# A mixture-of-experts stage whose outputs go to rows of their own, with the scores applied when they are read back

**Profiler page.** One profiled execution on the slowest core, in us unless ns is written; L12 is line 12 of the kernel. 1 busy time (PEld: TensorE's weight loads), 2 busy tenths in 40 slices (PEclk: granted clock), 3 DMA queues, 4 the chain that ended last, 5 costly groups with the idle time before them and its releaser, 6 DMA issues. The chain is left out here.

```text
span 1287.0 us, 18152 instructions
## 1 busy us (share of the span) xinstructions
PE 972.0 (76%) x6733; PEld 731.0 (57%) x6733; DVE 830.0 (64%) x1317; ACT 529.8 (41%) x853; POOL 608.9 (47%) x573
## 2 busy tenths in 40 slices
PE   5999678888799696676765586888876966667762
PEld 4787443433587486666665573344334866666752
DVE  6456788663434777777767255766536787777772
ACT  3343235555333135444444232455540444444441
POOL 2003564300000068888888536011000688888884
PEclk9999769897999869989889885799977699898896
DMA  4100223200000155666667304032002556666663
GB/s 146 42 1 3 50 50 53 33 20 2 5 1 1 47 197 134 160 160 163 148 153 186 62 18 86 6 51 51 6 1 72 174 134 161 161 161 163 151 145 66
DMA packets 57477, 110.20 MB, mean 86 GB/s; under 512 B 14474, under 2 KB 40474, under 8 KB 57372
## 3 DMA queue, kind: packets, MB, share of 16 engines
q1 hardware_dynamic: 28236, 69.71, 17.8%
q0 software_dynamic: 27648, 38.82, 17.4%
q10 hardware_dynamic: 1504, 0.50, 0.2%
HBM read 74.46 MB, written 22.54 MB: 75 GB/s over the span
## 5 line engine op out<-in xcount | busy, mean ns | idle before, releaser
L1021 POOL DMA_INDIRECT sums<-arena x124 | 199.7, 1610 | 57.6 <-issue 33.5
L942 DVE TENSOR_TENSOR wr_lo<-arena,wr_hi 128x1024 fp32r<-128x1024 f32 x62 | 166.9, 2691 | 91.9 <-ACT wr_hi L889 91.8
L1560 DVE TENSOR_REDUCE row_max<-all_banks 128x2 f32<-128x1024 f32 (+2 forms) x192 | 177.2, 952 | 50.3 <-PE all_banks L1675 37.0
L1379 ACT ACTIVATE late_part<-all_banks 128x1024 f32<-128x1024 f32 (+1 forms) x192 | 152.3, 809 | 131.5 <-PE all_banks L1675 83.9
L329 POOL TENSOR_TENSOR rstd<-vareps,half_neg 128x4 f32<-128x4 f32 x12 | 12.5, 1039 | 345.7 <-DVE vareps L312 257.4
L1002 POOL DMA_INDIRECT arena<-xn_rows,arena x124 | 127.7, 1030 | 96.7 <-DVE arena L786 68.1
L389 PE MATMUL all_banks<-xt_hi,wr_hi 128*128 128x256 f32 x496 | 161.9, 327 | 1.2 <-issue 1.2
L389 PE MATMUL all_banks<-xt_lo,wr_hi 128*128 128x256 f32 x496 | 156.1, 315 | 0.0
L389 PE MATMUL all_banks<-xt_hi,wr_lo 128*128 128x256 f32 x496 | 155.4, 313 | 0.0
L824 PE MATMUL all_banks<-ident,arena 128*128 128x128 f32 x248 | 45.2, 312 | 106.6 <-DMA arena<-xn_rows,arena 106.5
L389 PEld LDWEIGHTS all_banks<-xt_hi,wr_hi 128*128 128x128 f32 x496 | 111.9, 226 | 2.0 <-issue 2.0
(11 more groups left out here) (260 smaller groups left out, 2293.4 us busy)
## 6 DMA issues: line engine op xcount, KB each, us to landing
arena<-in_moe_w SPq DMA_DIRECT2D x62, 770.0 KB, 4.3
stacked<-turned_hi POOLq DMA_DIRECT2D x32, 64.0 KB, 3.5
stacked<-turned_hi SPq DMA_DIRECT2D x32, 64.0 KB, 3.1
xn_rows<-xn SPq DMA_DIRECT2D x2, 1024.0 KB, 4.5
sums<-x SPq DMA_DIRECT2D x2, 1024.0 KB, 4.6
arena<-xn_rows,arena POOLq DMA_INDIRECT x124, 4.0
sums<-arena POOLq DMA_INDIRECT x124
late_part<-in_attn_wqkv SPq DMA_DIRECT2D x2, 768.0 KB
```

What stands on the lines that cost most here:

```text
L942: dve.tensor_tensor(weights(j)[1][:, 0:EW], raw[j % 3][:, 0:EW], weights(j)[0][:, 0:EW].bitcast(F32), ALU.subtract)\
L1021: pool.indirect_dma_start(sums, of_half, m_y[j % 3][:, h * D:(h + 1) * D], None, compute_op=ALU.add).then_inc(s["scattered"], 16)
L1379: act.activation(probs[unit % 2][:, 2 * pair:2 * pair + 2, 0:w], rings[ring_of["exp", job]][:, :, 0:w], ACT.Exp, scale=HD ** -0.5).then_in ...
L1560: dve.reduce_max(row_max[:, b, GH * g + 2 * pair:GH * g + 2 * pair + 2, c], rings[ring_of["max", job]][:, :, 0:w], axis=AX_X).then_inc(s[" ...
```

**Old kernel.**

| | before |
|---|---|
| median of 3 runs (lowest to highest) | 1295.78 us (1289.56 to 1299.65) |
| profiled execution: its time, its span | 1288.9 us, 1287.0 us |
| busy in the span: PE, DVE, ACT, POOL | 972.0, 830.0, 529.8, 608.9 us |
| moved by DMA: total, mean | 110.20 MB, 86 GB/s |
| highest rate in one of 40 equal slices of the span | 197 GB/s |
| the two stretches of expert tiles | about 490 to 735 us, and about 1015 to 1270 us |

**Reference program.**

```python
# E = 16 experts, TOP_K = 4, hidden 256, T = 1024 tokens
logits = x @ router_weight.T + router_bias
top_val, top_idx = jax.lax.top_k(logits, TOP_K)
top_val = jax.nn.softmax(top_val, axis=-1)
router_scores = jnp.zeros_like(logits).at[jnp.arange(T)[:, None], top_idx].set(top_val)
gate_up = jnp.einsum('th,ehd->etd', x, gate_up_proj) + gate_up_proj_bias[:, None, :]
gate = jnp.minimum(gate_up[..., ::2], 7.0)
up = jnp.clip(gate_up[..., 1::2], -7.0, 7.0)
glu = gate * jax.nn.sigmoid(gate * 1.702)
out = jnp.einsum('etd,edh->eth', (up + 1.0) * glu, down_proj) + down_proj_bias[:, None, :]
out = (out * router_scores.T[:, :, None]).sum(axis=0)
# in the model: x = x + 0.5 * moe(layernorm(x)); x = x + attn(layernorm(x)); x = x + 0.5 * moe(layernorm(x))
```

**Modification.** The outputs of a tile are no longer added to `sums`. Each slot has a row of its own in `choice_rows` (choice k of token t in row k*1024 + t, padding behind them), a scatter is a plain write, and scatters of different tiles no longer wait for one another; a tile's scatter waits for nothing but the tile. At the end of the stage the four rows of each token, 4 MB in all, are loaded back into buffers of weights that are free then, and VectorE adds them to x with half the score as the factor. The scored down biases are added to x at the end of the stage too. The second matmul of the slots' scores (`slots_pe`) and its one-hot operands are gone. The one-hot operands that are left are made one column at a time. The bias moves from GpSimd to VectorE; the low part of the down weights stays on GpSimd. VectorE computes `hid_lo` ahead of `x_lo`. The copy of the normalised rows that only padding read is gone: padding reads row numbers modulo 1024. The last stage stores the output from x rather than from `sums`. Some more filler matmuls (`keep_busy`) keep TensorE at work, among them three in some steps of the attention `attn1`.

```diff
-        xn_rows, sums = (nc.dram_tensor(n, (T + 2 * P, D), F32, kind="Internal").ap() for n in ("xn_rows", "sums"))
+        xn_rows = nc.dram_tensor("xn_rows", (T, D), F32, kind="Internal").ap()
+        choice_rows = nc.dram_tensor("choice_rows", (TOPK * T + P * (2 * (TOPK * T + E * (2 * P - 1)) // (2 * P)), D), F32, kind="Internal").ap()
...
+        m_part = [w[:].rearrange("p c f -> p (c f)").bitcast(F32).rearrange("p (b d) -> p b d", d=D) for w in (*w1, *w3)]
...
             sp.wait_ge(*s.after("experts", 1))
-            for j in range(3):
-                load(j)
-            sp.wait_ge(*s.after("x_init", 4))
-            sp.dma_start(sums[0:T, :].rearrange("(b p) d -> p b d", p=P), x[:]).then_inc(s["acc_in"], 16)
-            sp.dma_start(sums[T:T + TILE, :].rearrange("(b p) d -> p b d", p=P), x[:, 0:2, :]).then_inc(s["acc_in"], 16)
-            for j in range(3, NT):
+            for j in range(NT):
                 load(j)
             if nxt:
                 attn_loads(sp, nxt[1], nxt[0])
-            sp.wait_ge(*s.after("scattered", 32 * NT))
-            if nxt:
-                for n in range(NHALF):
-                    sp.dma_start(x[:, 4 * n:4 * n + 4, :], sums[n * HALF:(n + 1) * HALF, :].rearrange("(b p) d -> p b d", p=P))\
-                      .then_inc(s[f"x_back{n}"], 16)
+            for i in range(3):
+                sp.wait_ge(*s.after(f"scattered{i}", 32 * len(range(i, NT, 3))))
+            for n in range(NHALF):
+                for k in range(TOPK):
+                    sp.dma_start(m_part[k][:, 4 * n:4 * n + 4, :],
+                                 choice_rows[k * T + n * HALF:k * T + (n + 1) * HALF, :].rearrange("(b p) d -> p b d", p=P))\
+                      .then_inc(s[f"x_back{n}{k // 2}"], 16)
...
         def hots_dve(dve, s):
-            link(dve, "dve", dve.tensor_tensor(hi_hot, bcast(r_count[:, 0:JH], 1, QS), bcast(m_hi_u, 2, JH), ALU.is_equal))
-            dve.tensor_tensor(token_hot.rearrange("p (b k) n -> p b k n", b=TB), hi_ones.rearrange("p (b k) n -> p b k n", b=TB),
-                              bcast(bcast(r_token, 2, TOPK), 3, JH), ALU.mult)
...
             for i in range(4):
-                dve.tensor_tensor(lo_hot[i // 2][:, 8 * (i % 2):8 * (i % 2) + 8, :], bcast(r_count, 1, 8),
-                                  bcast(m_lo_u[:, 8 * i:8 * i + 8], 2, P), ALU.is_equal).then_inc(s["lo_hots"], 1)
+                for q in range(8 * i, 8 * i + 8):
+                    dve.tensor_scalar(token_hot[:, q, :], r_count[:, 0:JH], m_hi[:, q:q + 1], r_token[:, q:q + 1], ALU.is_equal, ALU.mult)
+                    ins = dve.tensor_scalar(lo_hot[q // 16][:, q % 16, :], r_count, m_lo[:, q:q + 1], None, ALU.is_equal)
+                ins.then_inc(s["lo_hots"], 1)
...
+        def add_choices(dve, s, n):
+            if n == 0:
+                dve.wait_ge(*s.after("picked_scores", 1))
+                dve.wait_ge(*s.after("x_init", 4))
+            for k in range(TOPK):
+                if k % 2 == 0:
+                    dve.wait_ge(*s.after(f"x_back{n}{k // 2}", 32))
+                for b in range(4 * n, 4 * n + 4):
+                    q = TOPK * b + k
+                    ins = dve.scalar_tensor_tensor(x[:, b, :], m_part[k][:, b, :], m_score[:, q:q + 1], x[:, b, :], ALU.mult, ALU.add)
+                    if k == TOPK - 1 and b % 2:
+                        ins.then_inc(s["x_done"], 1)
+                if k < TOPK - 1:
+                    link(dve, "dve", ins)
...
         def moe_pe(pe, s, nxt):
...
-                if j == 0:
-                    slots_pe(pe, s)
                 down(j)
+            scores_pe(pe, s)
             if nxt:
-                keep_busy(pe, 0, 24)
+                pe.wait_ge(*s.after("y_done", NT))
+                keep_busy(pe, 5, 40)
                 head_turn_pe(pe, nxt[1], 0)
...
             def y(j):
                 act.wait_ge(*s.after("down", j + 1))
-                act.wait_ge(*s.after("slot_scores", 1))
-                behind(act, s, "scattered", 32 * (j - 2))
-                for h in range(2):
-                    ins = act.activation(m_y[j % 3][:, h * D:(h + 1) * D], banks[4 + j % 2][:, h * D:(h + 1) * D], ACT.Copy,
-                                         scale=m_slot[:, 2 * j + h:2 * j + h + 1])
-                ins.then_inc(s["y_done"], 1)
+                if j >= 3:
+                    act.wait_ge(*s.after(f"scattered{j % 3}", 32 * (j // 3)))
+                act.activation(m_y[j % 3], banks[4 + j % 2][:], ACT.Copy).then_inc(s["y_done"], 1)
...
         def moe_dve(dve, s, nxt):
...
+            def bias(j):
+                raw_landed(dve, s, j)
+                dve.tensor_tensor(m_bias[j % 3], raw[j % 3][:, EW:EW + EB], bias_one[:], ALU.add).then_inc(s["bias"], 1)
...
                 if j + 2 < NT:
+                    bias(j + 2)
                     split_lo(j + 2)
-                    x_lo(j + 2)
                 dve.wait_ge(*s.after("hid_hi", j + 1))
                 behind(dve, s, "down", j - 1)
                 dve.tensor_tensor(hid[j % 2][1][:], m_hid[j % 2], hid[j % 2][0][:].bitcast(F32), ALU.subtract).then_inc(s["hid_lo"], 1)
+                if j + 2 < NT:
+                    x_lo(j + 2)
+            x_init(dve, s)
+            add_choices(dve, s, 0)
...
         def moe_pool(pool, s, nxt):
...
             def scatter(j):
                 pool.wait_ge(*s.after("y_done", j + 1))
-                if j == 0:
-                    pool.wait_ge(*s.after("acc_in", 32))
-                behind(pool, s, "scattered", 32 * j)
                 for h in range(2):
-                    of_half = bass.IndirectOffsetOnAxis(m_token[:, 2 * j + h:2 * j + h + 1], 0)
-                    pool.indirect_dma_start(sums, of_half, m_y[j % 3][:, h * D:(h + 1) * D], None, compute_op=ALU.add).then_inc(s["scattered"], 16)
+                    of_half = bass.IndirectOffsetOnAxis(m_to[:, 2 * j + h:2 * j + h + 1], 0)
+                    pool.indirect_dma_start(choice_rows, of_half, m_y[j % 3][:, h * D:(h + 1) * D], None).then_inc(s[f"scattered{j % 3}"], 16)
...
             for j in range(NT):
-                if j + 2 < NT:
-                    bias(j + 2)
                 if j + 3 < NT:
                     gather(j + 3)
                 if j:
                     scatter(j - 1)
                 if j + 1 < NT:
                     split_down_lo(j + 1)
...
+                if g == GROUPS and (u < 7 or kind == "attn1"):
+                    keep_busy(pe, 0, 3)
...
-            sp.dma_start(out, sums[0:T, :]).then_inc(stored, 16)
+            for i in range(4):
+                sp.wait_ge(*plan[-1][1].after("x_done", i + 1))
+                sp.dma_start(out[2 * P * i:2 * P * (i + 1), :].rearrange("(b p) d -> p b d", p=P), x[:, 2 * i:2 * i + 2, :]).then_inc(stored, 16)
```

More of the change, by code:

```diff
@@ L569, in build @@
         at[0] = 0
-        route = cut(P + TOPK + QS + 32 + TB + JH)
+        route = cut(P + TOPK + QS + 32 + QS + JH)
         raw = [cut(EW + EB + ED) for _ in range(3)]
@@ L595, in build @@
         m_pos, m_score, m_pad = cut(QS), cut(QS), cut(JH)
-        m_slot_lo, m_slot = cut(JH), cut(JH)
-        m_pos_u, m_lo_u, m_hi_u, m_expert, m_token = (cut(n).bitcast(U32) for n in (QS, QS, QS, 32, JH))
-        m_score_hi, m_score_lo = (cut(QS).bitcast(F32R) for _ in range(2))
+        m_lo, m_hi = cut(QS), cut(QS)
+        m_pos_u, m_lo_u, m_hi_u, m_expert, m_to, m_from = (cut(n).bitcast(U32) for n in (QS, QS, QS, 32, JH, JH))
         assert at[0] <= 65 * 256 + 384
-        r_count, r_over, r_pick, r_tile, r_token, r_pad = parts_of(route, P, TOPK, QS, 32, TB, JH)
+        r_count, r_over, r_pick, r_tile, r_token, r_pad = parts_of(route, P, TOPK, QS, 32, QS, JH)
         lo_hot = [w1[i][:].rearrange("p c (q n) -> p (c q) n", n=P) for i in range(2)]
-        token_hot, hi_hot = (w[:].rearrange("p b d -> p (b d)")[:, 0:QS * JH].rearrange("p (q n) -> p q n", n=JH) for w in (w3[0], w2[1]))
-        hi_ones = hi_hot.bitcast(F32)
-        score_hot = [w[:].rearrange("p b d -> p (b d)")[:, 0:QS * JH].rearrange("p (q s n) -> p q s n", s=2, n=JH) for w in (w3[1], w2[0])]
+        token_hot = w3[0][:].rearrange("p b d -> p (b d)")[:, 0:QS * JH].rearrange("p (q n) -> p q n", n=JH)
+        m_part = [w[:].rearrange("p c f -> p (c f)").bitcast(F32).rearrange("p (b d) -> p b d", d=D) for w in (*w1, *w3)]
         xt_flat = [t[:].rearrange("p c t -> p (c t)") for t in (xt_hi, xt_lo)]
@@ L607, in build @@
                                    "w_hi w_lo down_hi down_lo bias".split(), NT)
[L608 to L611, removed]
+        MOE |= dict.fromkeys("logits centred exped masked scored scores_turned picked_scores indexed tokens experts".split(), 1)
+        MOE |= dict(logits_t=NHALF, logits_copied=NHALF, scores_copied=NHALF, ranked=2, lo_hots=4)
+        MOE |= dict(bias_out=4, x_init=4, route_in=16, xn_out=16, x_done=4, x_back00=32, x_back01=32, x_back10=32, x_back11=32)
+        MOE |= {f"scattered{i}": 32 * len(range(i, NT, 3)) for i in range(3)}
```

(96 more changed lines are left out.)

3 lines of the change are left out of this document (removed).

**Forecast.** The prediction took GpSimd to bound the expert tiles before, and VectorE with load and split waits after. Its terms, -93 - 16 + 30 - 10 = -89 us, gave about 1207 us, range 1172 to 1245.

**Outcome.** The kernel now needs 5.6% less time.

The changed kernel takes 1226.99 us, the median of 4 runs (1220.17 to 1238.6), against 1297.72 us before (1289.56 to 1305.68): a ratio of 0.944, 95% interval 0.935 to 0.953. The ratio leaves out the execution at 1238.6 us, which ran slow. The forecast of 1207 us lay 20 us too low.

A forecast was written before the change was run, and what follows sets the result against it.

The forecast's parts named there:

- the engine that sets the pace: Expert tiles before the change: the chain from one scatter to the next runs through GpSimd alone, 8.49 us a tile.
- two plain scatters: GpSimd in each tile: a plain scatter costs about a gather, 0.91 instead of 1.62 us, twice, saving 1.4 us.
- the whole 1.14 us of the bias: GpSimd's chain in each tile: moving the bias away takes its 1.14 us off the chain.
- 5.9 us: GpSimd's need per tile after the change, 8.49 - 1.14 - 1.4, so that it is no longer the slowest.
- hold a tile at 6.9: Tiles after the change: VectorE at 6.6 plus a small bias, and load and split waits, set about 6.9 us.
- not 93: Steady state of both expert stages: 1.6 us won in each of 2 x 29 tiles gives 93 us.
- the scatters' wait for each other: Ends of the stages: last scatters no longer wait for each other's landing, 8 us less per stage.
- 30 us on the reading back: Stage ends: 4.2 MB read back, 27 us at 157 GB/s, then VectorE adds; 18 us more at the end, 12 in the first stage.
- the heads of the stages: Start of each stage: without score operands and the wait for x with its biases, 5 us less each.
- The strongest rival: Plain scatters still cost GpSimd 1.6 us, tiles stay 8.2 us, reads eat the 17 us won: 1296 us; within 1% given 0.05.

**Why the prediction was right, and which of its terms were not.**

The change is 71 us faster (1226.99 against 1297.72 us), because GpSimd, which had no slack in the stretch of expert tiles, needs 7.07 instead of 8.41 us for a tile. The main cause is the plain scatter: with scatters that add put back alone, the changed kernel took 1301.28 us, 74 us more, and all of the gain was gone; a scatter then held GpSimd for 1.62 us instead of 1.03. With the bias put back alone it took 1261.76 us, 35 us more. With scatter, order and bias all undone it took 1325.56 us, so that GpSimd's part is worth 99 us, and the rest of the change costs 29, above all the reading back of the rows (in that kernel's trace the ends of the stages took 30.6 us longer than before).

- The prediction took GpSimd for the engine that sets the pace before. That was right: with GpSimd's instructions as before in the changed kernel a tile took 8.51 us again, whatever else had changed.
- It took 1.4 us a tile for two plain scatters, at the length of a gather. A plain scatter does take what a gather takes, but the 0.91 us read for a gather was only its part on the chain; a whole one took 0.98 to 1.02 us. Measured 1.63 + 1.57 against 1.00 + 1.08 us: 1.1 us.
- It took the whole 1.14 us of the bias off the chain. This step failed. The bias had 512 numbers to add, which takes some 0.2 us undisturbed, and spent most of its time waiting for VectorE's subtraction of 128 x 1024, ending 0.04 us behind it. Taken off GpSimd, it left the wait to the next instruction there, the first gather of a tile, which rose from 1.02 to 1.69 us. Moved alone in the kernel before, the bias gave 0.21 us a tile and 1286.0 us in all, and the gather rose to 1.81. Only beside the plain scatters is the move worth 0.65 us a tile.
- It said that GpSimd would then need 5.9 us and no longer be the slowest, and that VectorE and the waits of loads and splits would hold a tile at 6.9. A tile takes 7.07 us, but GpSimd still sets it: 142.87 us busy, 25.5 us of issue gaps and 1.4 us of waits in 170 us. VectorE holds the tile only by blocking GpSimd: with its subtraction cut to an eighth a tile took 6.50 us. VectorE's 6.6 us a tile before held much waiting for GpSimd, for the subtraction took 2.69 us on the mean then, takes 1.64 in the changed kernel, and 1.22 undisturbed. Two errors met here, and the length of the tile came out nearly right by luck, by way of the wrong engine. Over 58 tiles 1.34 us are 78 us, not 93; these 15 us are the largest part of the 20 us by which the forecast was low.
- It put 16 us on the scatters' wait for each other at the ends of the stages. The size is about that of the waits before, 14.9 us in all. But the order alone is worth less: with it put back among plain scatters, the kernel took 1235.06 us, within the spread of the runs, and the trace shows waits of 2.7 and 3.2 us in the two stages. With the adding put back as well the waits were 9.6 us; what took the rest of the 14.9 us away was not tested.
- It put 30 us on the reading back: 27 us of DMA at 157 GB/s, and adds behind it. The size was right, 27.8 us in the profiled executions (13.9 in each stage, where 12 and 18 were forecast for the first and the last), the mechanism only half: the first pieces were there 5 us after the load of them was issued, and from then on VectorE's adds followed without a gap for 13.5 us, with the rest of the loads underneath.
- It gave 10 us to the heads of the stages, which lose the score operands and the wait for x with its biases. From the first gather to the first scatter 11.4 us were won, but routing lost 5.9 of them, which the prediction had not looked at: in the first stage 64 small instructions for the one-hot operands take VectorE 13.4 us (445.40 to 458.84 us), where six wide ones had taken 9.1 (2.22 + 2.22 + 2.34 + 2.34).

The strongest rival, that a plain scatter costs GpSimd as much as an adding one, is refuted by the records: 1.03 against 1.61 us on the mean of 124.

The Trainium skill, page "SBUF — State Buffer", section "Who interferes with whom", says that a VectorE instruction with two inputs in SBUF contends with a GpSimd instruction that reads SBUF. The trace agrees: VectorE's subtraction, two inputs in SBUF, ended 1.09 us behind GpSimd's (1098.27 against 1097.18 us after the change), and before the change the bias ended 0.04 us behind VectorE's. The same section says "Issue order, not op shape, decides who blocks." The starts of the records don't bear that out: a tile later VectorE's record starts at 1103.23 us, 0.27 us ahead of GpSimd's subtraction, which still took its 1.11 us and ended first, by 1.09 us. GpSimd was issuing a scatter when VectorE's record started, so the order may have been settled by an instruction ahead of these two; no run here holds that apart.

What stays open: why the bias is worth 0.65 us a tile beside plain scatters and 0.21 us beside adding ones. The records show where the difference lies: with the bias put back beside plain scatters the first gather fell by only 0.47 us, where moving the bias in the kernel before had raised it by 0.79 us, and the first scatter rose by 0.21 us, because it now met VectorE's product of gate and up part and ended behind it (in 29 of 62 tiles). Why GpSimd and VectorE then meet at these places and not at others was not tested.

**What to carry to other kernels.**

If an engine has no gap in a stage, find out how much of each of its instructions is work and how much is waiting for a neighbour: an instruction that ends with another engine's, as the tiny bias did, gives its wait to its successor when it is moved. Look for the instruction whose own work can shrink; here a scatter that writes rows of its own, and a cheap sum at the end, was worth 74 us where moving the small one alone gave about 10. And subtract what the rest costs: the same trade cost 28 us at the ends of the two stages, which only a stage of many tiles pays back (here 1.34 us in each of some 30 tiles).

**What the runs showed of the hardware that was not expected.**

- An indirect DMA that adds holds GpSimd for 1.55 us at its issue even where VectorE is idle (the last ones before, at 1275.11 and 1276.97 us), a plain one for 0.96 us (the last ones after, at 1202.84 and 1204.10 us). The software queue moved the same 38.82 MB in 27648 packets with the adding scatters and in 15744 with plain ones.
- An engine's records hold its wait for the other: VectorE's subtraction of 128 x 1024 is 1.22 us long in the first tile before (at 460.18 us), and 2.69 us on the mean. Its end lay 1.09 us behind the end of GpSimd's subtraction of 128 x 512.
- The issue of an indirect gather on GpSimd waits for such a subtraction as well: it took 1.79 instead of 0.96 us, and ended 0.86 us behind it. A plain scatter does the same behind VectorE's product of 128 x 512, two inputs in SBUF: 1.48 instead of 0.96 us, ending 0.86 us behind it.
